# Eight short services per step on Pool, and expert tiles from the third body on

### What does this kernel compute?

```python
edge_index = jnp.stack([src, dst])
x = x + gnn(layernorm(x), edge_index, ...)
x = x + ffn(layernorm(x), ...)

# gnn
agg = segment_sum(h[src], dst)
z = (1 + eps) * h + agg
z = relu(z @ W1 + b1) @ W2 + b2
return relu(layernorm(z + h) * gamma + beta)

# ffn
xn = layernorm(x) * gamma + beta
top_vals, top_idx = top_k(xn @ Wr + br, 2)
w = softmax(top_vals)
y = sum over the two experts e of w_e * (gelu(xn @ W1[e] + b1[e]) @ W2[e] + b2[e])
```

### What does the change do?

A step gets eight services instead of four, each with one addition and one scatter. The first is due four batches behind the step's third window instead of three, and the others follow one batch apart instead of three. Tiles are computed from the third body on, and the 16 weight pieces are prepared in two bodies, up to ten in each. The flush keeps its 24 tiles. One more batch of one-hots is built ahead at the end of a body (`OPEN`), and on TensorE, ScalarE and VectorE some operations trade places inside a body. The core of the diff, with two of the moved operations:

```diff
-FFN_FROM = 3
+FFN_FROM = 2
-PIECES = 6
-
-SERVES = 4
-APART = 3
-OPEN = 3
+PIECES = 10
+
+SERVES = 2 * WPS
+APART = 4
+OPEN = 4
...
-                    ins = dve.tensor_scalar(at_f[:, i, 0:STEPS], upto[:, :, 2], float((i + 1) * APART), None, ALU.add)
+                    ins = dve.tensor_scalar(at_f[:, i, 0:STEPS], upto[:, :, 2], float(i + APART), None, ALU.add)
...
             body(1, 0)
-            body(2, 1)
-            with eng.Fori(0, (STEPS - 5) // 2) as j:
+            with eng.Fori(0, (STEPS - 3) // 2) as j:
                 for u in range(2):
-                    body(2 * j + 3 + u, u)
-            body(STEPS - 2, 0)
+                    body(2 * j + 2 + u, 1 - u)
             tail()
...
                 if i > 0:
                     tile_added()
-                add_tile(2 * i)
+                add_tile(i)
                 if i == 0:
                     wait_places()
-                send(2 * i)
-                send(2 * i + 1)
-                tile_added()
-                add_tile(2 * i + 1)
+                send(i)
...
                 if tiles:
                     expert_in(0, s)
+                    turn_tile(1)
                 gnn2(1, mB, mB_free)
                 if tiles:
-                    turn_tile(1)
                     expert_out(0)
                     expert_in(1, s)
...
                 if prep:
-                    prepare(b, 4)
+                    prepare(b, 6)
```

More of the change, by code:

```diff
@@ L954, in body @@
                     pe.sem_inc(tab_pe, -1)
-                sum_part(4 * b + 3, 1, 4, True, False)
+                sum_part(4 * b + 3, 1, 2, True, False)
                 sum_part(4 * b + 3, 1, None, False, True)
@@ L962, in body @@
                     expert_in(0, s)
+                    turn_tile(1)
                 gnn2(1, mB, mB_free)
                 if tiles:
-                    turn_tile(1)
                     expert_out(0)
                     expert_in(1, s)
+                    turn_tile(2)
                 sum_part(4 * b + 4, 0, 1, True, False)
-                if tiles:
-                    turn_tile(2)
                 sum_part(4 * b + 4, 0, 4, False, False)
@@ L989, in body @@
                     expert_in(4, s)
+                    turn_tile(5)
                 gnn1(0, mB, mB_free)
                 if tiles:
-                    turn_tile(5)
                     expert_out(4)
@@ L995, in body @@
                 gnn2(0, mB, mB_free)
+                if tiles:
+                    turn_tile(6)
                 sum_part(4 * b + 6, 0, 1, True, False)
                 if tiles:
-                    turn_tile(6)
                     expert_out(5)
@@ L1198, in prepare @@
                     weight_hi(m - 1)
-                if m == NPIECES:
-                    act.wait_ge(stage_free, 2)
-                    act.sem_inc(stage_free, -2)
             def first_step():
@@ L1227, in body @@
                     prepare(b, 0)
+                copy_zT(mB, mB_free)
                 act.wait_ge(xw_free, 1)
@@ L1230, in body @@
                 load_x(b + 1, s)
-                copy_zT(mB, mB_free)
                 relu_a(1, mB, mB_free)
@@ L1235, in body @@
                     load_tile(2, s)
+                if prep:
+                    prepare(b, 1)
+                if tiles:
                     high_tile(1)
@@ L1239, in body @@
                     scale_out(0)
+                    gelu(1, s)
+                    load_tile(3, s)
                 if prep:
-                    prepare(b, 1)
+                    prepare(b, 2)
                 y_is_free()
                 if tiles:
-                    gelu(1, s)
-                    load_tile(3, s)
                     high_tile(2)
@@ L1252, in body @@
                 if prep:
-                    prepare(b, 2)
+                    prepare(b, 3)
                 if tiles:
@@ L1256, in body @@
                     scale_out(2)
+                if prep:
+                    prepare(b, 4)
+                if tiles:
                     gelu(3, s)
@@ L1261, in body @@
                 if prep:
-                    prepare(b, 3)
+                    prepare(b, 5)
                 if tiles:
                     scale_out(3)
+                store_y(b)
+                if tiles:
                     gelu(4, s)
@@ L1267, in body @@
                     high_tile(5)
-                store_y(b)
                 relu_a(0, mB, mB_free)
-                if tiles:
-                    scale_out(4)
+                if prep:
+                    prepare(b, 6)
                 rows_are_sent(b)
@@ L1274, in body @@
                 if tiles:
+                    scale_out(4)
                     gelu(5, s)
                     load_tile(7, s)
-                if prep:
-                    prepare(b, 4)
+                norm_x(b + 1, s, 1)
                 if tiles:
                     high_tile(6)
-                norm_x(b + 1, s, 1)
+                if prep:
+                    prepare(b, 7)
                 if tiles:
@@ L1288, in body @@
                 gate_tanh()
+                if prep:
+                    prepare(b, 8)
                 if tiles:
                     high_tile(7)
-                if prep:
-                    prepare(b, 5)
-                if tiles:
                     scale_out(6)
@@ L1296, in body @@
                     act.sem_inc(tab_free, 1)
+                if prep:
+                    prepare(b, 9)
+                if tiles:
                     scale_out(7)
+                if isinstance(b, int) and b == FFN_FROM - 1:
+                    act.wait_ge(stage_free, 2)
+                    act.sem_inc(stage_free, -2)
             def flush_lists():
@@ L1668, in body @@
                 picks = not (isinstance(b, int) and b + 1 < FFN_FROM)
-                onehots_part(1, 4, False)
+                onehots_part(1, 2, False)
                 onehots_part(1, None, False)
@@ L1682, in body @@
                 moments(r)
+                if prep:
+                    prepare(b, 1)
                 deviations_1(1.0, EPS)
-                deviations_2()
                 onehots_part(0, 1, False)
@@ L1691, in body @@
                 if prep:
-                    prepare(b, 1)
+                    prepare(b, 2)
+                deviations_2()
                 onehots_part(0, None, False)
@@ L1704, in body @@
                 onehots_part(1, 4, False)
-                if prep:
-                    prepare(b, 2)
+                add_z(0)
                 moments(y)
-                add_z(0)
                 onehots_part(1, None, False)
@@ L1719, in body @@
                     low_tile(5)
-                if prep:
-                    prepare(b, 3)
                 open_window(4 * b + 6, 0)
                 onehots_part(0, 2, True)
+                affine_rows()
+                if prep:
+                    prepare(b, 6)
                 onehots_part(0, 1, False)
-                affine_rows()
                 if tiles:
@@ L1747, in body @@
                 if prep:
-                    prepare(b, 5)
+                    prepare(b, 9)
                 open_window(4 * b + 7, 1)
-                onehots_part(1, 3, True)
+                onehots_part(1, 4, True)
             def more_tiles(count, beside):
```

### Where does the old version spend its time?

The page is one execution under the profiler, slowest core; times in us unless marked ns, Lnnn a source line. Parts: engine busy times, 40 slices in busy tenths (PEclk is TensorE's granted clock), DMA queues, the critical chain, the costliest instruction groups (busy, mean ns, idle before and its releaser), DMA issues. The chain is left out here.

```text
span 3197.3 us, 69256 instructions
## 1 busy us (share of the span) xinstructions
PE 1958.7 (61%) x12257; PEld 1228.8 (38%) x12258; DVE 1389.9 (43%) x4107; ACT 957.2 (30%) x2393; POOL 2187.7 (68%) x2013
## 2 busy tenths in 40 slices
PE   0055477777777776776767666565656345557736
PEld 0022255554545454454444343332323113235424
DVE  6755555555545554554535344333334223122231
ACT  4512244443433333332323232222212102123213
POOL 2475556677677777777777777777777777777622
PEclk9976699998989888898988777787777667689858
DMA  7554334444444444444444444444444434445422
GB/s 235 184 142 126 119 96 110 118 114 115 113 111 108 121 112 117 112 117 113 121 120 112 113 118 111 108 118 110 115 110 115 104 107 111 127 110 114 84 64 31
DMA packets 275750, 368.59 MB, mean 115 GB/s; under 512 B 99226, under 2 KB 215834, under 8 KB 275102
## 3 DMA queue, kind: packets, MB, share of 16 engines
q0 software_dynamic: 115824, 261.68, 32.8%
q10 hardware_dynamic: 71134, 66.90, 7.2%
q1 hardware_dynamic: 88144, 33.36, 4.0%
HBM read 273.96 MB, written 87.82 MB: 113 GB/s over the span
## 5 line engine op out<-in xcount | busy, mean ns | idle before, releaser
L623 POOL DMA_INDIRECT ring<-normed_rows,idx_now x1568 | 1570.0, 1001 | 524.5 <-issue 432.7
L790 PE MATMUL psum<-ring,onehot 128*128 x1968 | 632.2, 460 | 633.8 <-PEq L786 617.6
L790 PEld LDWEIGHTS psum<-ring,onehot 128*128 x1968 | 211.5, 108 | 972.6 <-issue 874.3
L639 POOL DMA_INDIRECT out<-ys,node x215 | 357.2, 1662 | 227.6 <-POOLq L638 148.0
L917 PE MATMUL psum<-xhi,w1hi 128*128 128x128 f16 x1720 | 394.7, 236 | 109.2 <-PEq L911 102.4
L1364 DVE TENSOR_TENSOR onehot<-iota_k,dst_f 128x512 f32 x492 | 340.7, 694 | 151.3 <-DVEq L1361 147.2
L917 PE MATMUL psum<-xlo,w1hi 128*128 128x128 f16 x1720 | 380.1, 227 | 0.0
L917 PE MATMUL psum<-xhi,w1lo 128*128 128x128 f16 x1720 | 379.6, 227 | 0.8
L1602 DVE TENSOR_TENSOR hid_lo<-g,hid_hi 128x512 f16<-128x512 f32 x215 | 148.8, 692 | 526.9 <-DVEq L1601 521.1
L1146 ACT ACTIVATE g<-psum,fb1s 128x128 f32<-128x128 f32 x860 | 244.5, 366 | 328.9 <-ACTq L1144 327.9
L934 PE MATMUL psum<-w2hi,hid_hi 128*128 x860 | 264.1, 307 | 103.1 <-PEq L930 101.5
(11 more groups left out here) (202 smaller groups left out, 2527.7 us busy)
## 6 DMA issues: line engine op xcount, KB each, us to landing
tile_in<-routed_rows ACTq DMA_DIRECT2D x215, 136.0 KB, 2.7
ring<-normed_rows,idx_now POOLq DMA_INDIRECT x1568
xin<-in_x SPq DMA_DIRECT2D x10, 1280.0 KB, 8.8
normed_rows<-pair SPq DMA_DIRECT2D x10, 1280.0 KB
xw<-in_x ACTq DMA_DIRECT2D x25, 512.0 KB, 4.1
out<-y ACTq DMA_DIRECT2D x25, 512.0 KB
ys<-in_ffn_W ACTq DMA_DIRECT2D x16, 512.0 KB, 4.0
idx_now<-in_src_cols SPq DMA_DIRECT2D x398, 2.0 KB
```

Source lines behind the costliest of these rows:

```text
L623: pool.indirect_dma_start(ring[:, (g * U + j) * 2 * D:(g * U + j + 1) * 2 * D], None, table, bass.IndirectOffsetOnAxis(ap=idx_now[:, g, j: ...
L639: pool.indirect_dma_start(out, bass.IndirectOffsetOnAxis(ap=node[:, q:q + 1], axis=0), ys[:, q, :], None, compute_op=ALU.add).then_inc(add ...
L790: ins = pe.matmul(agg(bank), onehot[:, bass.ds(at + j * P, P)], ring[:, bass.ds(row + j * 2 * D, 2 * D)], start=start and j == 0, stop=False)
```

### How long did it take before?

| | before |
|---|---|
| median of 3 runs | 3201.24 us (3187.72 to 3207.98) |
| the profiled execution | 3199.0 us, span 3197.3 us |
| Pool busy | 2187.7 us, 68%, 2013 operations |
| TensorE matmul busy | 1958.7 us, 61% |
| VectorE busy | 1389.9 us, 43% |
| ScalarE busy | 957.2 us, 30% |
| gathers into the ring on Pool (L623) | 1568 of 1001 ns, 524.5 us idle before them |
| additions of tiles on Pool (L639) | 215 of 1662 ns, 227.6 us idle before them |
| scatters to the lists on Pool (L629) | 200 of 1035 ns, 164.4 us idle before them |

### What did the forecast say?

Pool was taken to bound the kernel where the change acts. Removed 34 us and added 35 us cancel, so about 3203 us, no change, range 3150 to 3260 us.

### Faster or slower?

The edit cost 0.94% of the run time.

The changed kernel takes 3225.65 us (3220.74 to 3234.76), the kernel before in the same rounds 3199.0 us (3187.72 to 3207.98): a ratio of 1.0094, 95% interval 1.0073 to 1.0115. It is slower by 0.9%: 26.65 us by the medians, 30 us by the ratio.

What follows compares the result with a forecast made beforehand.

Steps and rivals of the forecast that it cites:

- two sums that cancel: Whole kernel: 34 us removed by services and the third body's wait, against 35 us added by additions, weights and first tiles.
- Pool bounds the middle, about 5% can be won: Middle stretch: Pool busy 745.49 us plus 207 us of gaps, 952 of 1000 us, so about 5% can be won.
- The services give 15 us: Pool's services over 21 tiled steps: the second addition no longer waits for the first, 25 us at most, 15 us counted.
- The third body no longer waits 18.80 us for positions: Pool in the third body: its wait of 18.80 us for positions falls away.
- The longer weight bodies cost 15 us: Two weight bodies: four more pieces each on ScalarE and VectorE, 5 to 10 us a body, 15 us in all.
- Eight more additions cost 15 us: Pool: eight more tiles since the flush stays at 24, additions of 1.62 and 0.30 us each, 15 us.
- The new third body waits some 5 us for its first tiles: Third body: it waits for its first tiles in place of the fourth, some 5 us added.
- The strongest way to slower: Pool's batches: eight tests no longer hide behind gathers, 0.30 us more at each of 392 batches, 118 us, giving 3320 us.

### Why was the prediction right in its range, and where its steps missed?

The main cause of the slowdown is one that the forecast didn't have: the place of Pool's main loop in its program. For every body without tiles, Pool's program has a bulk block ahead of that loop (rounds of 32 gathers, a wait for the positions at which rows go into the lists, eight scatters). With one body less without tiles there is one block less, and the loop stands earlier. There the jump back from the end of a round of eight batches to its start costs more: the idle time before the first gather of a round, above the usual 0.30 us, sums to 41.2 us. With a copy of the block put in front of the loop, which never runs, these gaps fell to 15.0 us and the changed kernel from 1.0094 to 1.0006 (0.9987 to 1.0025) of the kernel before, 28 us. The opposite move agrees: with tiles from the fourth body on and all else as changed, the kernel took 0.9925 and the gaps were 12.8 us; with two of its blocks folded into one, so that the loop stands one block earlier, it took 1.0036 and the gaps were 41.2 us.

The forecast was no change, 3203 us in 3150 to 3260, as two sums that cancel; measured were 3225.65 us. The range held it, in part by luck: it is 110 us wide, and a gain that was larger than forecast made up for some of a cost that was left out. Point by point:

- Pool bounds the middle, about 5% can be won: right. Pool's operations with their gaps of 0.30 us fill 953 of 1000 us after the change, as 952 before.
- The services give 15 us, since the second addition of a service no longer waits for the first: the size was too small and the source wrong. With the services and the moved operations alone the kernel took 3164.6 us, 0.9920 (0.9892 to 0.9948), 25 us less. The waits before additions hardly moved (64.0 to 61.9 us over 176 additions), because twice as many of them are over 1 us (38 for 19), each shorter (1.9 us in the mean for 2.8). The gain lay in the wait for positions inside the loop, 18.5 to 1.3 us, and in the gaps at the jump back, 22.1 to 14.7 us. For the first of these the likely reason is that the first service is due a batch later; what the moved operations add to it no run shows.
- The third body no longer waits 18.80 us for positions: true of that wait, but the others grew. The waits ahead of the loop and at its first service were 15.10, 15.27, 18.80 and 22.37 us before, 71.5 in all, and are 17.85, 21.25 and 23.13 us, 62.2 in all: 9 us won, not 18.80.
- The longer weight bodies cost 15 us: the waits in these two bodies grew, by 2.8 and 6.0 us, but the time didn't follow measurably. With weights in two bodies and tiles still from the fourth it was 0.9925 (0.9898 to 0.9952), against 0.9920 (0.9892 to 0.9948) with three bodies.
- Eight more additions cost 15 us: that fits for additions ahead of the last gather, where Pool has done 184 instead of 176 before the 1504th gather, though no run prices these eight alone. The reason given, that the flush keeps its length, was wrong: with a flush of 16 tiles instead of 24 the kernel stayed at 1.0095 (1.0061 to 1.0129), since the flush's last eight additions run while Pool waits for the last step's positions (53.70 us of wait without them, 12.08 with them).
- The new third body waits some 5 us for its first tiles: no such wait shows on Pool. Its first addition came 0.30 us behind the gather ahead of it, before and after the change, and the wait for positions right behind it was 23.13 us after for 22.37 before.
- The strongest way to slower, 118 us from eight tests for each batch: it did not happen. With eight services Pool's gathers still follow each other at 0.30 us, and four services in place of eight made the changed kernel slower, 1.0156 (1.0129 to 1.0183).

The step that failed is the sum's silence on the loop itself: it took the code of Pool's loop to cost the same wherever it stands, and left out 26 us of gaps, 28 us of time. The parts are: services and moves -25 us, weights about 0, early tiles (from the third body on) with the loop kept in its place 1.0006 - 0.9925 or 26 us, the loop's place 28 us. They add up to the measured 27 to 30 us because each is the difference of one run to the next.

Of the 26 us of the early tiles, the eight additions are 15 us by estimate. The traces of the two runs that give the 26 us differ by 18.9 us up to the 1504th gather (23.9, of which 5.0 lie before the first gather). More waits before additions (63.8 to 74.0 us) stand against 6 us less wait for positions (77.2 to 71.4, those inside the loop counted). The rest, up to 7 us, is inside the intervals and stays open.

What makes the jump back slow was not seen directly, but more of the program is fetched in each round. The page of the profile counts packets in the queue of instructions: 594 in the changed kernel and 552 with the copy of the block in front of the loop, 42 more; 568 with the blocks folded and 527 without, 41 more. The loop covers the gathers from the 97th to the 1472nd in the first pair and from the 129th in the second, 43 and 42 rounds, so it jumps back 42 and 41 times: as many packets more as there are jumps, where the gaps are longer. The count alone doesn't set the gaps, as another loop shows (508 packets with four services, and gaps of 60.2 us), and most jumps show no gap. So a load of instructions at the jump is likely as the wait, and not shown. The Trainium skill, "Runtime: NRT & Kernel Launch", section "Instruction fetch mechanics", states that an engine holds a small window of its program, refilled in blocks of 16 KiB, and that a taken branch to a target outside it stalls until the target is fetched. By that rule where a loop begins and ends against the blocks would matter, and the two moves of the loop agree with it: same work, 28 us less and 35 us more. The packets are of 8.2 KB here (4.87 MB in 594), half of such a block, and it is about one of these more for each jump.

### What carries over to other kernels?

Where a long unrolled loop runs on the engine that bounds the kernel, look at the gap before the first instruction of each round, and compare it between two versions: code ahead of the loop that is added or removed moved the time by 1% here with no change of work (28 us less, 35 us more), and hid that part of the change was good. Before work is cut, find where it lies against the last wait: eight additions behind the last gather were free within the interval; eight ahead of it are 15 us by estimate (8 x 1.92). A wait that the change was not aimed at can be worth more than the one it was: the waits for positions inside the loop fell by 17 us, those before additions by 2.

### What did the runs show of the hardware beyond expectation?

The jump back of Pool's loop is hidden in most rounds (0.30 us before the gather) and shows, with 0.45 to 5.50 us in the changed kernel, mostly one to four batches behind a service, in which Pool waits for a semaphore (12 of its 17 gaps). How much it shows depends on where the loop stands in the program: 41.2 us in all, or 15.0 us with a block that never runs in front of it. A likely reading is that the sequencer, held up by the service's waits, has no lead left to hide it; that was argued, not tested. An accumulating scatter of 128 rows of 1 KB took 4.6 to 5.2 us from its start to the start of the next one that waited for it: 4.8 us with two scatters between (the kernel before), 4.8 to 5.2 with one (the changed kernel), 4.6 to 5.2 with none (behind its last gather).
